# The first expert unit: order of the last shared row, the second expert's up weights, and the waits behind them

**Trace summary.** The page is one execution under the profiler, slowest core; times in us unless marked ns, Lnnn a source line. Parts: engine busy times, 40 slices in busy tenths (PEclk is TensorE's granted clock), DMA queues, the critical chain, the costliest instruction groups (busy, mean ns, idle before and its releaser), DMA issues.

```text
span 1023.9 us, 16673 instructions
## 1 busy us (share of the span) xinstructions
PE 894.6 (87%) x4352; PEld 655.6 (64%) x4353; DVE 821.3 (80%) x1348; ACT 530.4 (52%) x1000; POOL 744.4 (73%) x465
## 2 busy tenths in 40 slices
PE   6787556679999899989999999879999999998993
PEld 2333244556666566656666565669989888897992
DVE  5788899999999899989999547648989887898000
ACT  3767834356666566656665332135555444453541
POOL 1535699899999799989994111248887868878873
PEclk9678765699999999999999999989999999999998
DMA  6467832482127622582210510355677776684433
GB/s 203 157 249 289 331 109 93 147 293 84 61 83 270 221 69 66 185 293 83 67 62 25 188 42 11 116 194 148 167 189 208 183 213 166 156 241 97 75 62 42
DMA packets 70259, 151.94 MB, mean 148 GB/s; under 512 B 7601, under 2 KB 24881, under 8 KB 64578
## 3 DMA queue, kind: packets, MB, share of 16 engines
q1 hardware_dynamic: 59682, 126.78, 36.0%
q0 software_dynamic: 10528, 24.65, 12.4%
HBM read 112.61 MB, written 38.80 MB: 148 GB/s over the span
## 4 chain that ended last, share of the span: by engine, by line
PE 50%; DVE 25%; issue 15%; DMA 3%; POOL 3%; ACT 2%; DVEq 1%; SPq 0%; POOLq 0%; ACTq 0%
PE bank L710 10%; DVE bank L1463 7%; PE bank L827 6%; PE bank L729 6%; PE bank L829 6%; PE bank L828 6%; PE bank L647 5%; DVE gs L1477 5%; PE bank L576 3%; DVE e_gu_lo L1628 2%; DVE e_gu_hi L1627 2%; DVE bank L1620 2%; DVE h_p L1463 1%; DVE p_acc L1403 1%; PE bank L603 1%
## 5 line engine op out<-in xcount | busy, mean ns | idle before, releaser
L1270 POOL TENSOR_TENSOR dbu<-bcs,m_w 128x2048 f32<-128x2048 f32 x64 | 296.6, 4636 | 19.4 <-DMA u_scratch<-p_u 8.5
L1000 ACT ACTIVATE bank<-m_dt,c_a 128x512 f32<-128x512 f32 x256 | 171.8, 686 | 168.3 <-DVE gs L1477 168.1
L1463 DVE TENSOR_TENSOR_SCAN bank<-bank,dbu 128x512 f32<-128x512 f32 x192 | 229.9, 1216 | 12.2 <-issue 7.6
L710 PE MATMUL bank<-ws_gu,f_xnT 128*128 128x352 f32 x576 | 189.4, 468 | 2.3 <-ACT f_hT L1022 2.0
L647 PE MATMUL bank<-ident,gs 128*128 128x128 f32 x768 | 134.2, 307 | 51.4 <-DVE gs L1477 43.5
L647 PEld LDWEIGHTS bank<-ident,gs 128*128 128x128 f32 x768 | 98.5, 156 | 105.2 <-DVE gs L1477 81.8
L827 PE MATMUL bank<-e_gu_hi,e_xT_hi 128*128 x376 | 130.5, 347 | 6.8 <-POOL e_xT_lo L1331 4.2
L710 PEld LDWEIGHTS bank<-ws_gu,f_xnT 128*128 128x128 f32 x576 | 104.7, 194 | 47.9 <-issue 3.4
L1477 DVE TENSOR_TENSOR gs<-bank,bcs 128x512 f32<-128x512 f32 x192 | 127.1, 669 | 0.0
L829 PE MATMUL bank<-e_gu_hi,e_xT_lo 128*128 x376 | 122.3, 325 | 0.0
L828 PE MATMUL bank<-e_gu_lo,e_xT_hi 128*128 x376 | 122.3, 325 | 0.0
(11 more groups left out here) (182 smaller groups left out, 1689.6 us busy)
## 6 DMA issues: line engine op xcount, KB each, us to landing
bcs<-bc_scratch SPq DMA_DIRECT2D x32, 1024.0 KB, 9.0
e_gu<-in_wgu SPq DMA_DIRECT2D x16, 1408.0 KB, 9.0
e_dn<-in_wdn SPq DMA_DIRECT2D x16, 512.0 KB, 4.1
p_x<-in_x SPq DMA_DIRECT2D x4, 1024.0 KB, 6.8
u_scratch<-p_u SPq DMA_DIRECT2D x4, 1024.0 KB, 4.3
silu_z_scratch<-p_sz SPq DMA_DIRECT2D x4, 1024.0 KB, 5.6
dt_scratch<-p_dt SPq DMA_DIRECT2D x4, 1024.0 KB, 4.9
m_dt<-dt_scratch SPq DMA_DIRECT2D x16, 256.0 KB, 3.7
```

What stands on the lines that cost most here:

```text
L710: last = mm(dst[:, 0:I], lhs[t], ws_gu[:, t, off:off + I], start=t == 0, stop=t == KH - 1)
L1000: f(HS[k % RING_H][:], m_dt[:, q % 2, :], ACT.Exp, scale=c_a[:, q, n:n + 1]).then_inc(exp_done, 1)
L1270: g.tensor_tensor(part_, Bs[:, gr * GRP:(gr + 1) * GRP, :], w, ALU.mult).then_inc(dbu_ready, 1)
L1463: v.tensor_tensor_scan(to, h, dbu[:, n, :], 0.0, ALU.mult, ALU.add).then_inc(scan_done, 1)
```

**Old kernel.**

| What | us |
| --- | --- |
| median of 3 runs | 1023.49 (1022.98 to 1025.4) |
| the profiled execution | 1025.69, span 1023.9 |
| busy in the span: TensorE, VectorE, GpSimd, ScalarE | 894.6, 821.3, 744.4, 530.4 |
| TensorE, VectorE busy in 660 to 673 | 6.14, 12.17 |
| TensorE, VectorE busy in 690 to 800 | 108.23, 97.01 |
| TensorE, VectorE busy in 800 to 910 | 106.27, 94.15 |
| TensorE, VectorE busy in 910 to 1024 | 92.94, 31.86 |

**Computes.**

```python
x = hidden_states.reshape(-1, H)                 # 2048 rows of 512, after a layer norm
scores = jax.nn.softmax(jnp.einsum('th,eh->te', x, gate_w), axis=-1)
topk_w, topk_idx = jax.lax.top_k(scores, K)      # 2 of 16 experts for each row
combine = jnp.sum(jax.nn.one_hot(topk_idx, E) * topk_w[..., None], axis=1)
gu = jnp.einsum('th,ehj->etj', x, w_gate_up)     # 512 x 704 for each expert
h = _swiglu(gu, I)                               # silu(gate) * up, I = 352
y = jnp.einsum('eti,eih,te->th', h, w_down, combine)
y = y + _swiglu(x @ shared_gate_up, SI) @ shared_down
```

**Patch.** Of the last shared row tile, the two gated halves move in among the three pieces of the first expert's down weights on VectorE, and TensorE runs its second turn and all its down products before the first unit's turn. ScalarE gets an activation with Silu after its last Tanh, and both copies of the turned halves before the first unit's copy. The row sum on VectorE moves ahead of the second expert's up weights; TensorE's wait for it moves behind the first two units, GpSimd's wait for the row's store to just before the first scatter.

```diff
@@ -859,12 +859,11 @@
                 last.then_inc(ey_ready, 1)
 
 
-            run(rows[NT + 1][4:SPLIT - 1])
+            run(rows[NT + 1][4:DOWN + 3])
             x_turn(0, 0, 16)
-            run(rows[NT + 1][SPLIT - 1:])
+            run(rows[NT + 1][DOWN + 3:])
             pe.wait_ge(hT_copied, 1 + 2 * (NT + 2))
             pe.wait_ge(h_ready, 1 + 2 * (NT + 2))
-            pe.wait_ge(down_added, 1 + NT + 2)
             pe.wait_ge(tables_ready, 1)
 
             def step(k, par, loads):
@@ -884,6 +883,7 @@
 
             step(0, 0, 16)
             step(1, 1, 32)
+            pe.wait_ge(down_added, 1 + NT + 2)
             with pe.Fori(1, UNITS // 2) as r:
                 for half in range(2):
                     step(r * 2 + half, half, (r + half) * 16 + 16)
@@ -1201,10 +1201,11 @@
                     h_copy(k - 1)
                 up_of(k)
 
+            f(f_nm[:], f_nm[:], ACT.Silu)
             hT_copy((NT + 1, 1), 0)
+            hT_copy((NT + 1, 1), 1)
             act.wait_ge(tables_ready, 1)
             x_copy(0, 0)
-            hT_copy((NT + 1, 1), 1)
             for k in range(UNITS):
                 step(k, k % 2)
             weigh(UNITS - 2, 1)
@@ -1353,7 +1354,6 @@
             g.memset(e_h[:, I:3 * P], 0.0)
             split_rows(0)
             gather(2)
-            pool.wait_ge(out_stored, 1 + 16 * (NT + 2))
             for k in range(UNITS):
                 if k < UNITS - 1:
                     split_rows(k + 1)
@@ -1362,6 +1362,8 @@
                 if k:
                     split_hidden(k - 1)
                 hidden_of(k)
+                if k == 2:
+                    pool.wait_ge(out_stored, 1 + 16 * (NT + 2))
                 if k > 1:
                     scatter(k - 2)
             split_hidden(UNITS - 1)
@@ -1601,7 +1603,7 @@
             first = NT - TB
             PIECES = 2 * KH + 3
 
-            def split(e, ring, end, stages=(0, 1, 2)):
+            def split(e, ring, end, stages=(0, 1, 2), behind={}):
 
                 gate, up = [[(P, t, half * I, I) for t in range(KH)] for half in range(2)]
                 dn = [(n, t, 0, H) for t, (r, n) in enumerate(IT)]
@@ -1638,6 +1640,8 @@
                         if j + 1 < len(pieces):
                             rounded(j + 1)
                         parts(j)
+                        if j in behind:
+                            behind[j]()
                     dve.wait_ge(lo_done, e * PIECES + at + len(pieces))
                     dve.sem_inc(done, 1)
 
@@ -1745,12 +1749,10 @@
             link(v.tensor_scalar(t_tok[:, 0:UNITS], TABLE[:, 0:UNITS], part[:], None, ALU.add))
             v.tensor_copy(t_w[:, UNITS:UNITS + 1], part[:]).then_inc(tables_ready, 1)
 
-            split(0, 0, None, (2,))
-            for c in range(2):
-                hidden((NT + 1, 1), c)
-            split(1, 1, None, (0, 1))
+            split(0, 0, None, (2,), {0: lambda: hidden((NT + 1, 1), 0), 1: lambda: hidden((NT + 1, 1), 1)})
+            split(1, 1, None, (0,))
             add_shared((NT + 1, 1))
-            split(1, 1, None, (2,))
+            split(1, 1, None, (1, 2))
             with dve.Fori(1, NE // 2) as r:
                 for ring in range(2):
                     e = r * 2 + ring
```

**After the run.** Run time went down by 0.57%.

| | before | after |
| --- | --- | --- |
| median of 12 runs each, us | 1022.37 (1017.64 to 1025.4) | 1015.86 (1009.15 to 1019.41) |
| ratio | | 0.9943, interval 0.9923 to 0.9963 |
| span of the profiled execution, us | 1023.9 | 1013.2 |

A forecast was written before the change was run, and what follows sets the result against it. TensorE was taken as short of released work at the seam and the pacing engine from there on; of 6.4 us gained at the first products, 4.4 remained at the third turn. 1023.5 less 4.5 gave 1019.0 us, range 1015.8 to 1021.0.

The forecast's parts named there:

- the second step of the prediction: Third unit: its gather, issued with the third expert's weight load near 667.4, delays the turn to about 674.6; 4.4 us gained.
- near 659.0 to 664.3: Last shared tile on TensorE: the 5.32 us of down products run then, against 661.48 to 666.80 before.
- near 667.6: First expert unit: its products start then instead of at 673.97, a gain of 6.4 us.
- 7.6 with the clock kept: First unit's products: the gain in us if TensorE's clock is not slowed, in place of 6.4.
- a slowed clock behind the wait for the gather: Third unit: TensorE's clock slowed after waiting for the gather; the top of the range, 1021.0 us.
- The way to slower: Third gather lands only behind the next down weights: third turn at 682.0, 3.0 us later, 1026.5 us; chance of slower 0.03.
- from there to the end: From the seam of shared rows and first expert unit onward, TensorE paces: busy 108.23 of 110 us after 690.
- What the first units gain should reach the end: Expert units: time gained at the seam carries through to the kernel's end, as TensorE paces from there.
- The term that was sized: Third unit's turn: waits until about 674.6, against 678.98 before, 4.4 us gained.
- the case named for the bottom: Third unit: the gather comes in time; the bottom of the range, 1015.8 us.

**Why the prediction was right.**

The prediction was a gain of 4.5 us, 1019.0 us in a range from 1015.8 to 1021.0. In 12 runs each the kernel went from a median of 1022.37 to 1015.86 us, and by the ratio it gained 5.8 us (3.8 to 7.9). Times at the seam between the shared rows and the expert units are counted below from VectorE's last copy of the routing tables; a unit's turn is its four transposes on TensorE, and its products follow.

**The main cause.** TensorE, ready to begin the expert units, was held by the row sum of the last shared tile, which VectorE makes only after all of the second expert's gate and up weights; GpSimd's wait for that row's store stood behind the same sum. Neither engine needed it there: the first expert product that overwrites the bank which the row sum reads, and the first scatter, come two units later. With the two waits alone moved later, and everything else as before, the kernel took 1014.2 us, 10.0 us less (6.8 to 13.3), and the third unit's turn came 8.49 us sooner. With the row sum made earlier together with the gated products, but both waits in their old places, it gained 4.6 us (1.4 to 7.7), as much as the whole change within the intervals. With the gated products' new place alone, it took 1022.31 us (ratio 0.9994): nothing. So the change removes one and the same wait twice, and the gated products' move by itself is not what gains. It serves the early row sum: with it the down products end 10.96 us after the last table copy in place of 13.74, and the row sum, which needs them, starts at 12.43.

**Where the rest of the gain went.** The early row sum is followed by its store, and behind that in SyncE's queue by the third expert's weight load. That this load would then collide with the third unit's gather was the second step of the prediction, and it held: the third unit's turn was forecast 4.4 us earlier and came 4.44 us earlier, after waiting 1.57 us for the gather. With that load held back until the gather had landed, and the rest of the change kept, the wait was gone and the turn came 1.63 us sooner; the time, 1015.05 us (7.6 us less than before, 4.8 to 10.3), agrees with that but does not show it alone.

The kernel with only the waits moved has the third turn 4.05 us ahead of the whole change, and the traces split that: its first products start 0.85 us earlier (13.50 us against 14.35 after the last table copy); from the first to the last of the first unit's matmuls it takes 1.47 us less, at the full clock in place of the lower one for the first half (3.77 us against 5.24); and from the last of them to the third turn 1.73 us less, as there is no wait for the gather (0.16 us against 1.89). The 0.85 us comes although its down products end 2.35 us later: there the first unit's turn runs ahead of the down products and its copies and split are hidden behind them, while in the whole change the turn comes behind them and TensorE idles 1.33 and 1.00 us for a copy and a split.

**Step by step.**

- The last down products "near 659.0 to 664.3": counted from the last table copy they were to start at 5.9 us and started at 5.64. Right. The idle time before the change that this was to shorten, 6.43 us, was not all for the row sum: its last 1.23 us lie behind the sum's end at 672.00.
- The first products "near 667.6", a gain of 6.4 us: it was 6.56. Right, although the copies and the split after the first unit's turn took 3.56 us and not 3.2; the turn itself came sooner than forecast.
- The gain at the first products would be "7.6 with the clock kept": the clock was not kept. In the whole change the first unit's early matmuls start 0.29 us apart, the later ones 0.16 us. It cost nothing, because the gather set the third turn: in the kernel with the whole change but both waits in their old places that unit ran at the full clock, and its third turn came at 21.54 us, against 21.48. Here the prediction had the order wrong; it feared a slowed clock behind the wait for the gather, and the clock was slow ahead of it and full behind it.
- The way to slower, a gather that lands only behind the next down weights: it did not happen. Those were issued at 675.19, when the third unit's turn had run since 672.45.
- TensorE "from there to the end" as the pacing engine: that was read from one stretch. TensorE is busy 108.23 and 106.27 of 110 us in the two stretches after 690, but only 92.94 of the last 114 us.
- "What the first units gain should reach the end": within the intervals, yes, all the same. The table gives, from each trace, the distance from the last table copy to the third unit's gated product, and from there to the last unit's.

| kernel | to the third product, us | gain there, us | third to last product, us | measured gain, us |
| --- | --- | --- | --- | --- |
| before | 38.28 | | 311.91 | |
| the whole change | 33.66 | 4.62 | 308.33 | 5.8 (3.8 to 7.9) |
| waits moved alone | 29.73 | 8.55 | 309.71 | 10.0 (6.8 to 13.3) |
| the change with the old waits | 33.73 | 4.55 | 310.27 | 4.6 (1.4 to 7.7) |
| gated products' place alone | 38.37 | -0.09 | 307.97 | 0.6 (-1.8 to 3.1) |
| the change, third load held back | 32.16 | 6.12 | 309.84 | 7.6 (4.8 to 10.3) |

Every gain at the seam lies inside the interval of its measured gain. The stretch from the third product to the last varies by 3.9 us from trace to trace and does not follow the change: it is shortest in the kernel that gains nothing at the seam. So the trace pair's further 3.58 us there, like its 2.09 us ahead of the seam, is not shown to belong to the change.

- The size: 4.5 us stood against 5.8 measured. The term that was sized, the third turn, was off by less than 0.1 us; the rest of the difference is inside the interval. That the time fell into the range is in part luck: 1015.86 us lies 0.06 us above its bottom, and the case named for the bottom, a gather that comes in time, did not happen. The median of before had moved as well, from 1023.49 in 3 runs to 1022.37 in 12, which is 1.1 of the 3.1 us by which the time came out lower than 1019.0.

What stays open: whether the order of turns and copies or the early row sum is to blame for the slow clock of the whole change's first unit. No kernel was run with the waits moved and only one of the two. Nor was one of the two waits moved alone. In the trace of before, GpSimd's next work behind its wait (675.59) was released by ScalarE's copy of the second unit's rows, so TensorE's wait was the one that held the seam. With both waits moved, GpSimd does that work 3.06 us before the row sum starts (667.69 against 670.75), so its old wait would have held it there. That both had to move is argued from these rows and not measured.

**What to carry to other kernels.**

Before moving work so that a wait ends earlier, ask whether the waiting engine needs the result there at all: here the wait could simply stand two units later, and that alone gained 10.0 us (6.8 to 13.3), where the whole change gained 5.8 (3.8 to 7.9). The intervals overlap a little; in the traces the third unit's turn came 4.05 us sooner with the two waits alone. Work that ends earlier also releases what hangs on it: the early row sum released a large weight load just when a small gather with a near deadline was issued. Moving work ahead of a wait that stays only lengthens the wait, as the gated products showed, with 8.60 us of idle time in place of 6.43.

**What the runs showed of the hardware.**

A gather on its own queue did not share the DMA engines evenly with a load issued 0.15 us ahead of it, in the trace of the whole change. In the 4 us from 666 to 670 the load's queue moved 1.20 MB and the gather's 0.05 MB, and only as the load ran out did the gather move (0.46 MB in the next 2.5 us, against 0.24). With the load held back, a gather issued at the same point had landed within 4.4 us of its issue; with the load ahead, the turn that waits for it came 7.39 us after the issue. The Trainium skill, page "DMA: Bandwidth & Descriptors", section "Queues, rings and completion order", says that a DMA engine goes round between the queue rows but drains a whole packet of one ring, typically some 9 to 17 descriptors and at most 64, before it switches. The trace agrees with coarse turns in its 1.20 against 0.05 MB. It counts 425 pieces of the load's queue in these 4 us, about 27 for each of the 16 engines, against 13 of the gather's in all; if a piece is a descriptor, that is more than the typical packet and less than the largest. How the load was cut into these packets no run here shows.

The longest idle gap did not tell at which of its two levels TensorE's clock would stand. After gaps of 1.33 and 1.00 us the whole change's first unit began with matmuls 0.29 us apart, at a granted clock of 0.50, the lower level of 1.2 GHz. The same order with the third load held back, and the same two gaps, showed the same 0.29 us. After one gap of 2.98 us, in the change with both waits in their old places, the matmuls ran 0.16 us apart from the second on, at a granted clock of 1.00, the level of 2.4 GHz. A gap of 8.60 us, with the gated products moved alone, was followed by the lower level again (0.50). Each is one traced execution, and what made the difference stays open.
